# Cross-attention and feed-forward: ring users last in TensorE's slot with a lag of two, and mask and maximum of a head in fused VectorE operations with an additive mask tile

## The chip, the cores and the metric

The kernel runs on one core of a Trainium2 chip (trn2). The metric is the device time of one execution in microseconds (us); lower is better. A core has five engines with a queue each, worked off in order: TensorE (PE, with PEld for its weight loads), VectorE (DVE), ScalarE (ACT), GpSimd (POOL) and SyncE (SP), which issues the transfers. They wait for each other by semaphores.

## The reference

```python
x = x + attention(layernorm(x), ctx, ctx, mask, Wq, bq, Wk, bk, Wv, bv, Wo, bo)
x = x + ffn(layernorm(x), W1, b1, W2, b2)

def attention(q, k, v, mask, ...):                     # 16 heads of 32
    qh, kh, vh = heads(q, Wq, bq), heads(k, Wk, bk), heads(v, Wv, bv)
    scores = einsum('bhqd,bhkd->bhqk', qh, kh) / sqrt(32)
    scores = where(mask == 0, -1000000000.0, scores)
    out = einsum('bhqk,bhkd->bhqd', softmax(scores), vh)
    return out.transpose(0, 2, 1, 3).reshape(b, -1, 512) @ Wo.T + bo

def ffn(h, W1, b1, W2, b2):
    return relu(h @ W1 + b1) @ W2 + b2
```

x is (2, 2048, 512), ctx (2, 128, 512), the mask (2, 1, 2048, 128) of int32; all else is float32. The inner size of the feed-forward part is 2048.

## The kernel before

Tokens are worked in 8 blocks of 512 (4 tiles of 128), the two batches in turn. Matrices are split in a high and a low part, and each product of two of them is three matmuls (`three`, lines 455 to 457). First comes attention for all blocks, then the feed-forward part for all.

A block of attention has 16 units, numbered u = 4c + t: a group c of four heads, and in it the tile of 128 tokens t (in the code `divmod(u, 4)` gives c and j, and the j is at once the buffer of sc, pr and the bank). I call the four units of one c a quarter. TensorE's work is written in 16 slots, one to a unit: at the head of a quarter the scores of its 16 head and tile pairs into four banks (L504); in each slot a few steps of the "jobs", the q products of this block's groups 1 to 3, the q product of group 0 of the next block (q0) and the output products of the block before (o), as the table `STEPS` gives them (kind, which, first and last of 4 steps; a step is three matmuls of 512 columns); and the users of the ring.

The ring is two PSUM banks used in turn (`RING`). Its users are the transpose of a unit's scaled exponentials pr (`turn`, L515), the product of these with v (`p_v`, L525) in the slots `PV_SLOTS`, and the transposes of the next block's normalised x (`x_turn`, L483) in the slots `X_SLOTS`. Each waits until the user before the last has been read out: by pT on ScalarE (L683) for a turn, by oT_lo on VectorE (L784) for a p_v, by xT_lo on VectorE (L767) for an x. A unit's turn stands `LAG` = 3 slots behind the unit. In a slot, TensorE issues the scores, p_v, the turn, the job steps, and last the x transpose.

The softmax of a unit goes through four engines: VectorE copies the scores over a tile that GpSimd has filled with -1e9, where the mask allows (`copy`, L853), the copies one or two units ahead (`COPIES`); then takes the negated maximum of the four heads in one operation (L866); ScalarE computes exp for each head, with its row sum (L691); VectorE takes the reciprocal of the sums (`invert`, L841); GpSimd scales pr by it (L950); TensorE turns it. VectorE's loop over the units is:

```python
for u in range(UNITS):
    c, j = divmod(u, 4)
    for ahead in COPIES[j]:
        copy(blk, 4 * c + ahead)
    for t in STATS_SLOTS.get(u, ()):
        count(t, blk.at(16, 32))
    if not (blk.first and u == 0):
        invert(*blk.unit(u - 1))
    dve.wait_ge(masked, blk.at(UNITS, u + 1))
    dve.tensor_reduce(neg_max[:, j, :], sc[:, j], AX.X, ALU.max, negate=True).then_inc(maxed, 1)
    ...
        late(*blk.unit(u - 1))
```

`late` reads the job banks (q at L773, x2 = res at L778) and the x transposes of the slot before; `count` and `mean` are the layernorm statistics, GpSimd's `rstds` the root, `normalise` (L761) its use.

Of the kernel before, what the change touches and what calls it, by code (L numbers as in the profile page):

```python
# [38 lines left out]
B = 2  # L39
# [15 lines left out]
LAG = 3  # L55
STAGE = 3
EPS = 1e-5
MASKED = -1000000000.0
# [22 lines left out]
V_SLOTS = {1: 0, 2: 1}  # L81
# [91 lines left out]
def build(nc, x, ctxT, mask, wqT, bq, wkT, bk, wvT, bv, woT, bo, w1, b1, w2, b2, x2_dram, out):  # L173
    ctx = ExitStack()
    with ctx:
# [112 lines left out]
        masked = sem("masked")  # L288
# [13 lines left out]
        passed = sem("passed")  # L302

        zeroed = sem("zeroed")
        made = sem("made")
        filled = sem("filled")
# [38 lines left out]
        def _(sp):  # L345
# [24 lines left out]
            def attention(blk):  # L370
# [12 lines left out]
                if not blk.last:  # L383

                    wait(sp, masked, blk.at(UNITS))
                    sp.dma_start(mask_sb[:, 1 - b], mask_v[1 - b, blk.i + b]).then_inc(in_mask[1 - b], 16)
# [65 lines left out]
        def _(pe):  # L452
# [45 lines left out]
            def scores(blk, c):  # L498
                wait(pe, masked, blk.at(UNITS, TILES * c))
# [62 lines left out]
            def attention(blk):  # L562
                for u in range(UNITS):
# [5 lines left out]
                    if u in PV_SLOTS and not (blk.first and PV_SLOTS[u] == GROUPS - 1):  # L569
                        p_v(blk, PV_SLOTS[u], late_by=int(PV_SLOTS[u] == GROUPS - 1))  # L570
                    if blk.first and u == LAG:
                        pe.wait_ge(v_ready, B)
                    if not (blk.first and u < LAG):
                        turn(blk, u)
                    for kind, which, k0, k1 in STEPS[u]:
# [8 lines left out]
                        job_steps(blk.job(kind, which), JOB_BANK[blk.bank(kind, which)], kind, which, k0, k1, blk)  # L584
                    if u in X_SLOTS:
                        t = X_SLOTS[u]
                        x_turn(ring(blk, "x", t), t, blk.x_no(t) + 1)
                    if blk.first and u == 0:
                        k_product(2)
                        k_product(3)  # L590
                    if blk.first and u in V_SLOTS:
                        if u == min(V_SLOTS):
                            pe.wait_ge(in_v, 16)
                        v_product(V_SLOTS[u])

# [49 lines left out]
            pe.wait_ge(masked, UNITS * NB)  # L645
# [4 lines left out]
            turn(end, 2)  # L650
# [13 lines left out]
        def _(act):  # L664
# [21 lines left out]
            def exps(blk, u):  # L686
# [26 lines left out]
            def attention(blk):  # L713
                for u in range(UNITS):
                    if u in PV_SLOTS and blk.pv(u):
# [3 lines left out]
                    exps(blk, u)  # L719
# [28 lines left out]
        def _(dve):  # L748
# [68 lines left out]
            def late(blk, u):  # L817

                for kind, which, job, n in blk.jobs(u):
# [8 lines left out]
                if u in X_SLOTS:  # L828
                    t = X_SLOTS[u]
                    x_lo(blk.x_no(t), RING_BANK[RING.index(("x", t)) % 2], t, 1 - blk.b)  # L830
                if blk.first and u == 0:
                    k_out(2)
                    k_out(3)
                if blk.first and u in V_SLOTS:
                    v_out(V_SLOTS[u])
# [7 lines left out]
            def copy(blk, u):  # L843
# [4 lines left out]
                if c == 0:  # L848
                    dve.wait_ge(filled, blk.at(4, j + 1))
                if u == 0:  # L850
                    dve.wait_ge(in_mask[blk.b], blk.i * 16 + 16)
# [215 lines left out]
```

## Time and profile before

| | us |
|---|---|
| median of 3 runs | 1181.02 (1180.19 to 1181.83) |
| the profiled execution | 1182.14, its span 1180.2 |
| TensorE busy | 1099.3 |
| VectorE busy | 550.1 |
| ScalarE busy | 415.1 |
| GpSimd busy | 329.9 |

Attention lies in the first 450 us of the span and the feed-forward part behind it. Busy times are read stage by stage, since a stage without a full engine is set by waits. A row gives the start and length of an operation and, in brackets, how long its engine stood idle before it and what ended that. The next row's start may lie before the end of a row: operations of one engine overlap a little.

### The profile page before, as it was taken

The page shows a single profiled execution, that of the slowest core. Times are in us where ns is not written, and L with a number is a line of the kernel's source. Part 1 is how long each engine was busy: PE and PEld are TensorE (multiplying, and loading weights), DVE is VectorE, ACT ScalarE, POOL GpSimd, SP SyncE. Part 2 cuts the span into 40 slices and gives each one's busy share as a digit, 9 for nine tenths or more (in the row PEclk, how much of TensorE's full clock was granted, in tenths as well). Part 3 has the DMA queues.
Part 4 walks back from the last instruction along what each step waited for, and adds up shares of the span by engine and source line. Part 5 has one row for each costly group of instructions (what it writes and reads, how often), then busy time and mean ns, then how long its engine had stood idle before and what let it go on. Part 6 is the DMA issues. An engine that isn't in the chain of part 4 may idle for free.

```text
span 1180.2 us, 17570 instructions
## 1 busy us (share of the span) xinstructions
PE 1099.3 (93%) x5988; PEld 870.7 (74%) x5988; DVE 550.1 (47%) x1032; ACT 415.1 (35%) x1379; POOL 329.9 (28%) x340
## 2 busy tenths in 40 slices
PE   7778979888798978999999999999999999999998
PEld 6455657556565656888888888888888888888887
DVE  5657677686876763443323323323323323324212
ACT  2567777677787753111111111111111111111110
POOL 2354445353554566980200200200200200200100
PEclk9969999899998988999999999999999999999999
DMA  8010211212121323512002002101101101100100
GB/s 312 11 35 29 90 55 64 72 63 71 54 90 63 99 72 119 185 36 77 31 1 74 34 0 71 36 0 67 40 0 63 44 0 58 49 0 20 52 1 36
DMA packets 46182, 67.01 MB, mean 57 GB/s; under 512 B 4272, under 2 KB 17072, under 8 KB 46128
## 3 DMA queue, kind: packets, MB, share of 16 engines
q1 hardware_dynamic: 45696, 66.34, 17.0%
q8 instruction: 27, 0.44, 0.2%
q14 instruction: 27, 0.22, 0.1%
q10 hardware_dynamic: 432, 0.01, 0.0%
HBM read 49.56 MB, written 16.78 MB: 56 GB/s over the span
## 4 chain that ended last, share of the span: by engine, by line
PE 75%; DVE 11%; ACT 6%; issue 5%; DMA 1%; POOL 1%; DVEq 1%; SPq 0%; ACTq 0%
PE bank L455 22%; PE bank L456 22%; PE bank L457 22%; ACT pr L691 6%; PE bank L504 4%; DVE neg_max L866 3%; PE bank L483 3%; PE bank L515 2%; DVE xn L761 2%; DVE qT L773 1%; DVE xT_lo L767 1%; PE bank L525 1%; DVE sc L853 1%; DVE row_inv L841 1%; DVE stats L751 1%
## 5 line engine op out<-in xcount | busy, mean ns | idle before, releaser
L735 ACT ACTIVATE h_raw<-bank,b_col 128x512 f32<-128x512 f32 x128 | 88.2, 690 | 592.7 <-PE bank L457 592.7
L885 DVE CAST h_hi<-h_raw 128x512 fp32r<-128x512 f32 x128 | 65.0, 507 | 457.2 <-ACT h_raw L735 457.2
L691 ACT ACTIVATE pr<-sc,neg_max 128x128 f32<-128x128 f32 x512 | 198.9, 391 | 61.3 <-DVE neg_max L866 59.2
L455 PE MATMUL bank<-w_chunk,h_lo 128*128 128x512 f32 x512 | 200.5, 392 | 0.0
L455 PE MATMUL bank<-xT_hi,w_chunk 128*128 128x512 f32 x512 | 199.9, 390 | 0.0
L456 PE MATMUL bank<-xT_lo,w_chunk 128*128 128x512 f32 x512 | 199.5, 390 | 0.0
L457 PE MATMUL bank<-xT_hi,w_chunk 128*128 128x512 f32 x512 | 199.5, 390 | 0.0
L457 PE MATMUL bank<-w_chunk,h_hi 128*128 128x512 f32 x512 | 199.3, 389 | 0.0
L456 PE MATMUL bank<-w_chunk,h_hi 128*128 128x512 f32 x512 | 199.2, 389 | 0.0
L950 POOL TENSOR_TENSOR pr<-pr,row_inv 128x512 f32<-128x512 f32 x128 | 133.1, 1040 | 217.6 <-DVE row_inv L841 217.6
L941 POOL TENSOR_TENSOR res<-res,b_row 128x512 f32<-128x512 f32 x32 | 45.4, 1450 | 409.9 <-DMA res<-x_between 409.9
L515 PEld LDWEIGHTS bank<-ident,pr 128*128 128x128 f32 x512 | 63.6, 151 | 71.7 <-POOL pr L950 23.5
L515 PE MATMUL bank<-ident,pr 128*128 128x128 f32 x512 | 87.8, 299 | 29.5 <-DVE xT_lo L767 19.9
L853 DVE COPY_PREDICATED sc<-mask_sb,bank 128x512 f32<-128x512 int32 x128 | 90.9, 737 | 51.2 <-PE bank L504 51.1
L455 PEld LDWEIGHTS bank<-xT_hi,w_chunk 128*128 128x128 f32 x512 | 96.4, 188 | 19.9
L457 PEld LDWEIGHTS bank<-xT_hi,w_chunk 128*128 128x128 f32 x512 | 96.3, 188 | 20.1
L456 PEld LDWEIGHTS bank<-xT_lo,w_chunk 128*128 128x128 f32 x512 | 96.4, 188 | 19.9
L457 PEld LDWEIGHTS bank<-w_chunk,h_hi 128*128 128x128 f32 x512 | 96.1, 188 | 20.1
L456 PEld LDWEIGHTS bank<-w_chunk,h_hi 128*128 128x128 f32 x512 | 96.2, 188 | 19.6
L455 PEld LDWEIGHTS bank<-w_chunk,h_lo 128*128 128x128 f32 x512 | 96.1, 188 | 19.4
L889 DVE TENSOR_TENSOR h_lo<-h_raw,h_hi 128x512 fp32r<-128x512 f32 x128 | 101.3, 792 | 3.4
L691 ACT ACTIVATION_READ_ACCUMULATOR pr<-sc,neg_max 128x1 f32 x512 | 96.5, 188 | 0.0
(60 smaller groups left out, 1345.5 us busy)
## 6 DMA issues: line engine op xcount, KB each, us to landing
xn<-in_x SPq DMA_DIRECT2D x32, 256.0 KB, 2.6
res<-in_x SPq DMA_DIRECT2D x32, 256.0 KB, 2.8
x_between<-res SPq DMA_DIRECT2D x32, 256.0 KB, 2.0
xn<-x_between SPq DMA_DIRECT2D x32, 256.0 KB, 2.7
w_stage<-in_w SPq DMA_DIRECT2D x32, 256.0 KB, 3.6
res<-x_between SPq DMA_DIRECT2D x32, 256.0 KB, 3.1
out<-res SPq DMA_DIRECT2D x32, 256.0 KB, 2.2
mask_sb<-in_mask SPq DMA_DIRECT2D x8, 256.0 KB, 3.2
```

The source lines that it names most:

```text
L455: pe.matmul(out_ap, a_lo, b_hi, start=start, stop=False)
L456: pe.matmul(out_ap, a_hi, b_lo, start=False, stop=False)
L457: return pe.matmul(out_ap, a_hi, b_hi, start=False, stop=stop)
L504: last = pe.matmul(S_BANK[j][:, t * KEYS:(t + 1) * KEYS], qT[own, c % 2, t * P:(t + 1) * P], kT[own, c, blk.batch, :], start=True, stop=True)
L515: last = pe.transpose(dst[:, t * P:(t + 1) * P], pr[:, u % 4, t, :], ident[:, :])
L691: last = act.activation(pr[:, j, t, :], sc[:, j, t, :], ACT.Exp, bias=neg_max[:, j, t:t + 1], accum_out=row_sum[:, j, t:t + 1])
L735: act.activation(h_raw[:, m % 2, :], UP_BANK[m % 2][:, :], ACT.Relu, bias=b1_col[:, m:m + 1]).then_inc(relued, 1)
L853: dve.copy_predicated(sc[:, j], mask_sb[:, blk.b], S_BANK[j][:, :].rearrange("p (t k) -> p t k", k=KEYS)).then_inc(masked, 1)
L885: dve.tensor_copy(h_hi[:, m % 2, :], h_raw[:, m % 2, :]).then_inc(hi_done, 1)
L889: dve.tensor_tensor(h_lo[:, m % 2, :], h_raw[:, m % 2, :], h_hi[:, m % 2, :].bitcast(F32), ALU.subtract).then_inc(h_ready, 1)
L941: pool.tensor_tensor(res[:, t, :], res[:, t, :], row[:], ALU.add).then_inc(biased, 1)
L950: pool.tensor_tensor(pr[:, j], pr[:, j], row_inv[:, j, :].unsqueeze(2).to_broadcast([P, 4, KEYS]), ALU.mult).then_inc(scaled, 1)
```

## The change

Four things change. The lag is 2, and `p_v`, the turn and x stand last in TensorE's slot, behind the job steps; the tables of steps and slots are drawn up anew, with x transposes in slots 7, 8, 9 and 11 and p_v one slot earlier. Mask and maximum are one helper of four operations, each of which adds a mask tile to the negated scores of a head and takes the minimum; each is two instructions, since the accumulator is read by a second one; exp gets scale -1. The mask tile (-3e38 or 0) is made by GpSimd once a block from the integers, in place of four memsets. In VectorE's `late` oT_lo and xT_lo stand ahead of the jobs, and ScalarE does exp before the copies.

```diff
-LAG = 3
+LAG = 2
-MASKED = -1000000000.0
+MASKED = -3.0e38
 STEPS = {
-    0: [("q", 1, 0, 2)], 1: [("q", 1, 2, 4), ("q", 2, 0, 1)], 2: [("q", 2, 1, 4)], 3: [("o", 0, 0, 1)],
...
+    0: [("q", 1, 0, 1)], 1: [("q", 1, 1, 4)], 2: [("q", 2, 0, 2)], 3: [("q", 2, 2, 4), ("o", 0, 0, 1)],
...
-X_SLOTS = {6: 0, 7: 1, 8: 2, 9: 3}
+X_SLOTS = {7: 0, 8: 1, 9: 2, 11: 3}
-PV_SLOTS = {3: 3, 7: 0, 11: 1, 15: 2}
-STATS_SLOTS = {1: (0,), 2: (1,), 3: (2, 3)}
+PV_SLOTS = {2: 3, 6: 0, 10: 1, 14: 2}
+STATS_SLOTS = {0: 0, 1: 1, 2: 2, 3: 3}
-APPLY_SLOTS = {5: (0,), 6: (1,), 7: (2, 3)}
+APPLY_SLOTS = {5: 0, 6: 1, 7: 2, 9: 3}
...
+        mask_at = top[0]
         mask_sb = sb("mask_sb", [P, 2, TILES, KEYS], I32)
+        mask_bias = sb("mask_bias", [P, 2, TILES, KEYS], at=mask_at)
...
             def scores(blk, c):
-                wait(pe, masked, blk.at(UNITS, TILES * c))
+                wait(pe, maxed, blk.at(UNITS, TILES * c))
...
-                    if u in PV_SLOTS and not (blk.first and PV_SLOTS[u] == GROUPS - 1):
-                        p_v(blk, PV_SLOTS[u], late_by=int(PV_SLOTS[u] == GROUPS - 1))
-                    if blk.first and u == LAG:
-                        pe.wait_ge(v_ready, B)
-                    if not (blk.first and u < LAG):
-                        turn(blk, u)
                     for kind, which, k0, k1 in STEPS[u]:
...
+                    if blk.pv(u):
+                        p_v(blk, PV_SLOTS[u], late_by=int(PV_SLOTS[u] == GROUPS - 1))
+                    if not (blk.first and u < LAG):
+                        turn(blk, u)
...
             turn(end, 1)
             up(0, 1)
-            turn(end, 2)
             p_v(end, GROUPS - 1, late_by=1)
...
                     last = act.activation(pr[:, j, t, :], sc[:, j, t, :], ACT.Exp, bias=neg_max[:, j, t:t + 1],
-                                          accum_out=row_sum[:, j, t:t + 1])
+                                          scale=-1.0, accum_out=row_sum[:, j, t:t + 1])
...
             def late(blk, u):
+                if blk.pv(u):
+                    oT_low(blk, u)
+                if u in X_SLOTS:
+                    t = X_SLOTS[u]
+                    x_lo(blk.x_no(t), RING_BANK[RING.index(("x", t)) % 2], t, 1 - blk.b)
                 for kind, which, job, n in blk.jobs(u):
...
-                dve.copy_predicated(sc[:, j], mask_sb[:, blk.b],
-                                    S_BANK[j][:, :].rearrange("p (t k) -> p t k", k=KEYS)).then_inc(masked, 1)
+                for t in range(TILES):
+                    last = dve.tensor_tensor_reduce(
+                        sc[:, j, t, :], S_BANK[j][:, t * KEYS:(t + 1) * KEYS], mask_bias[:, blk.b, t, :],
+                        -1.0, 3.4e38, ALU.add, ALU.min, neg_max[:, j, t:t + 1])
+                last.then_inc(maxed, 1)
...
-                    dve.wait_ge(masked, blk.at(UNITS, u + 1))
-                    dve.tensor_reduce(neg_max[:, j, :], sc[:, j], AX.X, ALU.max, negate=True).then_inc(maxed, 1)
...
-            def fill(t):
-                pool.memset(sc[:, t], MASKED).then_inc(filled, 1)
+            def make_bias(blk):
+
+                pool.wait_ge(in_mask[blk.b], blk.i * 16 + 16)
+                pool.sem_inc(seen, 1)
+                pool.tensor_scalar(mask_bias[:, blk.b], mask_sb[:, blk.b], 0.0, MASKED, ALU.is_equal,
+                                   ALU.mult).then_inc(bias_made, 1)
...
-            for t in range(TILES):
-                fill(t)
             rstds(1)
+            make_bias(blocks_first[0])
             pool.wait_ge(in_wq, 16)
...
-                    if u > UNITS - TILES and not blk.last:
-                        fill(u - 1 - (UNITS - TILES))
-                    if u == 0 and not blk.first:
-                        fill(TILES - 1)
+                    if u == UNITS - 1 and not blk.last:
+                        make_bias(Block(blk.i + blk.b, 1 - blk.b))
```

TensorE, slots 7 and 8 of the second block, before (L515 is a turn, L483 an x transpose, L504 the scores, L525 a p_v; the three lines of `three` are a job step):

```order
L483 MATMUL bank<-ident,xn 128x128 x4
L525 MATMUL bank<-pT,v_sb 32x512 x4
L515 MATMUL bank<-ident,pr 128x128 x4
L455 MATMUL bank<-xT_hi_73,wq_lo 128x512
L456 MATMUL bank<-xT_lo_74,wq_hi 128x512
L457 MATMUL bank<-xT_hi_73,wq_hi 128x512
L483 MATMUL bank<-ident,xn 128x128 x4
L504 MATMUL bank<-kT,qT 128x128 x16
L515 MATMUL bank<-ident,pr 128x128 x4
```

The same place after, from the last job step of slot 7 to the second x transpose:

```order
L459 MATMUL bank<-xT_hi_73,wq_hi 128x512
L517 MATMUL bank<-ident,pr 128x128 x4
L485 MATMUL bank<-ident,xn 128x128 x4
L506 MATMUL bank<-kT,qT 128x128 x16
L457 MATMUL bank<-wo_hi,oT_lo 128x512
L458 MATMUL bank<-wo_lo,oT_hi 128x512
L459 MATMUL bank<-wo_hi,oT_hi 128x512
L517 MATMUL bank<-ident,pr 128x128 x4
L485 MATMUL bank<-ident,xn 128x128 x4
```

The first x transpose stood two ring users ahead of a turn, with p_v between; it now stands at the end of slot 7, and the next x has the whole of slot 8, scores and a job step, between it and the first.

VectorE at the head of the third quarter of the second block, before (L853 the copy, L866 the maximum, L767 xT_lo):

```order
L853 COPY_PREDICATED sc<-mask_sb,bank 128x512 x2
L841 RECIPROCAL row_inv<-row_sum 128x4
L866 TENSOR_REDUCE neg_max<-sc 128x4
L773 TENSOR_SCALAR qT<-bank,bq_col 128x512
L767 TENSOR_TENSOR xT_lo_66<-bank,xT_hi_65 128x4x128
L853 COPY_PREDICATED sc<-mask_sb,bank 128x512
```

The same place after, from the last pair of the eight that stand for units 8 and 9:

```order
L856 ISA sc,neg_max<-bank,mask_bias 128x128
L856 ISA neg_max 128x1
L845 RECIPROCAL row_inv<-row_sum 128x4
L768 TENSOR_TENSOR xT_lo_66<-bank,xT_hi_65 128x4x128
L774 TENSOR_SCALAR qT<-bank,bq_col 128x512
L856 ISA sc,neg_max<-bank,mask_bias 128x128
L856 ISA neg_max 128x1
```

xT_lo has moved ahead of q, and ahead of both stand eight pairs in place of two copies, the maximum being in the pairs.

## Rows read from the trace of the kernel before

**Rows 1.** Windows: stretch, length, busy time (count) by engine, granted clock, DMA, GB/s.

```profile
core 0: us, PE busy (x) PEld busy (x) DVE busy (x) ACT busy (x) POOL busy (x), PEclk, DMA share, GB/s
0.00:24.00 24.00, 17.63 (x100) 15.32 (x101) 11.70 (x21) 4.50 (x7) 8.48 (x18) 0.93 0.97 338
138.00:188.60 50.60, 42.94 (x340) 31.11 (x340) 37.78 (x77) 38.21 (x153) 24.61 (x27) 0.97 0.22 69
240.30:292.20 51.90, 44.40 (x336) 32.32 (x336) 37.81 (x77) 38.46 (x153) 24.62 (x27) 0.93 0.20 66
394.10:450.00 55.90, 42.28 (x316) 29.59 (x317) 38.51 (x76) 38.64 (x153) 33.80 (x35) 0.87 0.30 92
450.00:1180.20 730.20, 726.11 (x3262) 601.13 (x3260) 237.19 (x407) 105.83 (x166) 114.54 (x104) 1.00 0.13 43
```

**Rows 2.** Windows, the third quarter of the block from 240.30.

```profile
266.00:280.60 14.60, 12.22 (x90) 9.34 (x89) 9.21 (x18) 9.46 (x35) 5.40 (x5) 0.83 0.22 72
```

**Rows 3.** Timeline of VectorE: start us, length us, then operation, [idle before].

```profile
242.04 1.37 DVE L853 COPY_PREDICATED sc<-mask_sb,bank 128x512 f32<-128x512 int32 x2 [1.18 <-PE bank L504]
...
252.99 1.37 DVE L853 COPY_PREDICATED sc<-mask_sb,bank 128x512 f32<-128x512 int32 x2
...
268.23 1.35 DVE L853 COPY_PREDICATED sc<-mask_sb,bank 128x512 f32<-128x512 int32 x2 [3.45 <-PE bank L504]
269.48 0.16 DVE L841 RECIPROCAL row_inv<-row_sum 128x4 f32<-128x4 f32 x1
269.56 0.65 DVE L866 TENSOR_REDUCE neg_max<-sc 128x4 f32<-128x512 f32 x1
270.13 0.74 DVE L773 TENSOR_SCALAR qT<-bank,bq_col 128x512 f32<-128x512 f32 x1
270.79 0.68 DVE L767 TENSOR_TENSOR xT_lo<-bank,xT_hi 128x512 fp32r<-128x512 f32 x1
...
282.04 1.37 DVE L853 COPY_PREDICATED sc<-mask_sb,bank 128x512 f32<-128x512 int32 x2 [1.29 <-PE bank L504]
...
293.69 0.75 DVE L853 COPY_PREDICATED sc<-mask_sb,bank 128x512 f32<-128x512 int32 x1 [0.93 <-PE bank L504]
```

**Rows 4.** Timeline of TensorE in the same block.

```profile
263.40 0.65 PE L515 MATMUL bank<-ident,pr 128*128 128x128 f32 x4 [2.53 <-DVE xT_lo L767]
...
271.60 1.11 PE L483 MATMUL bank<-ident,xn 128*128 128x128 f32 x4 [2.38 <-DVE xT_lo L767]
...
280.56 1.17 PE L504 MATMUL bank<-kT,qT 32*128 32x128 f32 x32
...
288.84 1.06 PE L525 MATMUL bank<-pT,v_sb 128*32 128x512 f32 x8
289.84 0.66 PE L515 MATMUL bank<-ident,pr 128*128 128x128 f32 x4
290.25 0.48 PE L455 MATMUL bank<-wo_hi,oT_lo 128*128 128x512 f32 x1
...
290.80 0.39 PE L457 MATMUL bank<-wo_hi,oT_hi 128*128 128x512 f32 x1
291.03 0.40 PE L455 MATMUL bank<-wo_hi,oT_lo 128*128 128x512 f32 x1
```

**Rows 5.** Timeline of ScalarE: exp of two units, and pT.

```profile
284.06 0.40 ACT L691 ACTIVATE pr<-sc,neg_max 128x128 f32<-128x128 f32 x1 [1.10 <-DVE neg_max L866]
...
285.62 0.57 ACT L683 ACTIVATE pT<-bank 128x512 f32<-128x512 f32 x1
286.56 0.40 ACT L691 ACTIVATE pr<-sc,neg_max 128x128 f32<-128x128 f32 x1 [0.37 <-DVE neg_max L866]
```

**Rows 6.** Timeline of GpSimd: a scaling, and the root behind it.

```profile
254.50 1.04 POOL L950 TENSOR_TENSOR pr<-pr,row_inv 128x512 f32<-128x512 f32 x1 [1.03 <-DVE row_inv L841]
...
255.78 1.02 POOL L937 TENSOR_TENSOR rstd<-rstd,minus_half 128x4 f32<-128x4 f32 x1
```

**Rows 7.** Timeline of the start: GpSimd's first split of wq, and TensorE's first job.

```profile
13.49 0.62 POOL L928 TENSOR_SCALAR wq_hi<-wq_raw 128x512 fp32r<-128x512 f32 x1 [4.33 <-DMA wq_raw<-in_wqT]
...
18.38 0.66 PE L455 MATMUL bank<-xT_hi,wq_lo 128*128 128x512 f32 x1 [3.02 <-issue]
```

More of the change, by code:

```diff
@@ L287, in build @@
         wq_ready = sem("wq_ready")
-        masked = sem("masked")
         maxed = sem("maxed")
@@ L302, in build @@
         passed = sem("passed")
+        seen = sem("seen")
         zeroed = sem("zeroed")
         made = sem("made")
-        filled = sem("filled")
+        bias_made = sem("bias_made")
         scaled = sem("scaled")
@@ L383, in attention @@
                 if not blk.last:
-                    wait(sp, masked, blk.at(UNITS))
+                    wait(sp, maxed, blk.at(UNITS))
                     sp.dma_start(mask_sb[:, 1 - b], mask_v[1 - b, blk.i + b]).then_inc(in_mask[1 - b], 16)
@@ L584, in attention @@
                         job_steps(blk.job(kind, which), JOB_BANK[blk.bank(kind, which)], kind, which, k0, k1, blk)
+                    if blk.first and KV_SLOTS.get(u) == "k":
+                        k_product(2)
+                        k_product(3)
+                    if blk.first and KV_SLOTS.get(u) == "v":
+                        pe.wait_ge(in_v, 16)
+                        v_product(0)
+                        v_product(1)
+                    if blk.first and u == LAG:
+                        pe.wait_ge(v_ready, B)
+                    if blk.pv(u):
+                        p_v(blk, PV_SLOTS[u], late_by=int(PV_SLOTS[u] == GROUPS - 1))
+                    if not (blk.first and u < LAG):
+                        turn(blk, u)
                     if u in X_SLOTS:
@@ L587, in attention @@
                         x_turn(ring(blk, "x", t), t, blk.x_no(t) + 1)
[L588 to L594, printed above, removed]
             all_pairs(pe, attention)
@@ L644, in _ @@
             turn(end, 0)
-            pe.wait_ge(masked, UNITS * NB)
+            pe.wait_ge(maxed, UNITS * NB)
             pe.wait_ge(x_out, FFN_X)
@@ L714, in attention @@
                 for u in range(UNITS):
-                    if u in PV_SLOTS and blk.pv(u):
+                    exps(blk, u)
+                    if blk.pv(u):
                         oT_out(blk, u)
@@ L718, in attention @@
                         pT_out(blk, u)
-                    exps(blk, u)
                     if u in X_SLOTS:
@@ L827, in late @@
                         q_out(job, JOB_BANK[n], 0, blk.at(UNITS, TILES * (GROUPS - 1)))
[L828 to L831, printed above, removed]
+                if blk.first and KV_SLOTS.get(u) == "k":
                     k_out(2)
                     k_out(3)
-                if blk.first and u in V_SLOTS:
-                    v_out(V_SLOTS[u])
+                if blk.first and KV_SLOTS.get(u) == "v":
+                    v_out(0)
+                    v_out(1)
             def invert(blk, u):
@@ L860, in attention @@
                         copy(blk, 4 * c + ahead)
-                    for t in STATS_SLOTS.get(u, ()):
-                        count(t, blk.at(16, 32))
+                    if u in STATS_SLOTS:
+                        count(STATS_SLOTS[u], blk.at(16, 32))
                     if not (blk.first and u == 0):
                         invert(*blk.unit(u - 1))
-                    dve.wait_ge(masked, blk.at(UNITS, u + 1))
-                    dve.tensor_reduce(neg_max[:, j, :], sc[:, j], AX.X, ALU.max, negate=True).then_inc(maxed, 1)
-                    for t in STATS_SLOTS.get(u, ()):
-                        mean(blk.at(TILES, TILES + t), t)
+                    if u in STATS_SLOTS:
+                        mean(blk.at(TILES, TILES + STATS_SLOTS[u]), STATS_SLOTS[u])
                     if not (blk.first and u == 0):
                         late(*blk.unit(u - 1))
-                    for t in APPLY_SLOTS.get(u, ()):
-                        normalise(t, blk.at(1, 2))
-                    if u in PV_SLOTS and blk.pv(u):
-                        oT_low(blk, u)
+                    if u in APPLY_SLOTS:
+                        normalise(APPLY_SLOTS[u], blk.at(1, 2))
             all_pairs(dve, attention)
```

7 lines of the change are left out of this document (3 added, 4 removed), and 6 rows, old and new, of the table STEPS.

## The prediction

> **What bounds the kernel now.** I read the windows of the program first. From 450 us to the end the feed-forward part keeps TensorE busy for 726.11 of 730.20 us at full clock [rows 1]; nothing in that part is edited, so the change can only act on the attention part before it. There a block of 512 tokens takes 50.60 to 51.90 us, and no engine is full: in the block from 240.30 TensorE is busy for 44.40 us, VectorE 37.81, ScalarE 38.46, GpSimd 24.62 [rows 1]. A stage with no full engine is set by waits, so I went on to the timelines of that block.
>
> A block is 16 units in 4 quarters (one quarter is the four units of a head group, and starts with the scores of that group). VectorE's first masked copy of each quarter starts at 242.04, 252.99, 268.23, 282.04 and 293.69 [rows 3], so the quarters last 10.95, 15.24, 13.81 and 11.65 us, 51.65 in all. The two middle ones are the long ones. In them TensorE stands still for 2.53 us ahead of a transpose of pr and for 2.38 us ahead of a transpose of x, each time until VectorE has written xT_lo and so emptied the ring bank [rows 4]. The clock belongs to the same place: the granted clock over 266.00 to 280.60 is 0.83 of 2.4 GHz [rows 2], directly behind the first of these gaps.
>
> A second limit is a loop between two engines. Exp of a unit starts at 284.06 and of the next at 286.56, 2.50 us later, having waited 0.37 us for neg_max [rows 5]: the maximum of unit u+1 stands in VectorE's queue behind the reciprocal of unit u, which needs exp of unit u. The exps of a unit and one copy pT fill only 284.06 to about 286.1.
>
> **The price of the four fused operations.** Before, a unit costs VectorE a copy and a maximum. Two copies fill 268.23 to 269.48, so 0.63 us each of the queue; the maximum fills 269.56 to 270.13, 0.57 us; together 1.20 us [rows 3]. Each row lasts about 0.09 us longer than the distance to the next start: the reciprocal lasts 0.16 us but is followed after 0.08 [rows 3]. So an operation takes its duration less 0.09 from the queue. After, a unit is four times a pair: the add with minimum over 128 columns, and a read of the accumulator. Nothing in the trace is this pair. The nearest row for the first is xT_lo, 512 columns from PSUM and SBUF, 0.68 us; 128 columns have 384 fewer, and at one column per 0.96 GHz cycle that is 0.40 less. That rate is an estimate from the rows: 0.68 us over 512 columns leaves 0.15 us fixed, about what the tiny reciprocal of 4 columns takes (0.16). So 0.28 us, or 0.19 of the queue. The second is like the reciprocal, 0.08 to 0.10. I take a pair P = 0.285 us and a unit T = 1.14, 0.06 less than before. The bounds: P = 0.27 (0.19 + 0.08); and if the read waits until the first operation has ended, 0.28 + 0.09 = 0.37, T = 1.48; if nothing overlaps, 0.28 + 0.17 = 0.45, T = 1.8. I take the low side because every VectorE and ScalarE row here, small or large, overlaps its follower by 0.09 us.
>
> The Trainium skill, "VectorE: DVE Perf Modes", section "Rules for kernel authors", speaks against this change: do not fuse for speed, make operations few; here two become eight. Its section "The DRAIN you can't avoid" says that the next operation starts only when the pipe is empty. The reciprocal followed after half its duration contradicts the strong reading of that.
>
> **The new cycle, quarter by quarter.** I set t = 0 where the first fused operation of a quarter starts and follow the chain that ends last, with these steps: scores start to first VectorE operation 1.48 (280.56 to 282.04 [rows 3, 4]); xT_lo or oT_lo start to TensorE 0.81 (270.79 to 271.60 [rows 3, 4]); a transpose 0.41, a p_v 1.00, a job step of three matmuls 0.78 where it begins a run and 0.69 inside one (289.84 to 290.25, 288.84 to 289.84, 290.25 to 291.03, and one matmul each 0.23 from 290.80 to 291.03 [rows 4]); an op of 512 columns 0.60 to 0.66 of VectorE's queue [rows 3].
> Quarter 0: VectorE has 4T of fused work, then four statistics, x2, q, three reciprocals and means, 4.4 us, ahead of oT_lo, which now comes in the slot after its p_v; then 0.8, a transpose 0.4 and 1.5: 4T + 7.1 = 11.7. Before, TensorE was dense here and took 10.95: 0.7 lost.
> Quarter 1: the reciprocal of unit 3 at 2T lets GpSimd scale and then make rstd, which takes it from 254.50 to 256.80 [rows 6], 2.3 us, with 0.5 for the two hand-overs; the first normalise starts at 2T + 2.8. Then it, a unit, x2, another normalise, and oT_lo: 3T + 5.2. Then 0.8, a transpose, the x transpose 0.45 and 1.5: 3T + 8.3 = 11.7. Before 15.24: 3.5 gained. This is where the change pays: x moves out of slot 6, and no ring bank waits for xT_lo.
> Quarter 2: x 1 needs xT_lo of x 0. That stands behind two fused units: 2T + 0.1, + 0.8 = 3.2 us, while TensorE has work until 0.8. The gap of 2.4 us is still there. Then TensorE is dense: 2T + 10.55 = 12.8. Before 13.81: 1.0 gained, of which part is the clock.
> Quarter 3: x 3 now comes in slot 11 instead of 9, and q0 of slot 13 needs its xT_lo, again behind two fused units: 2T + 0.9 = 3.2, a new gap of 2.4 us; then seven steps, transposes and p_v: 2T + 10.4 = 12.7. Before 11.65: 1.0 lost.
> Sum 11T + 36.35 = 48.9 us at full clock. ScalarE is never last: its exps of a unit and its copy need 2.0 us, and the maxima are ready one or two units ahead, so the 2.50 us loop is gone, and VectorE's queue and TensorE's gaps are late next.
>
> To compare, the clock must be added. 51.90 us at 0.93 and 50.60 at 0.97 [rows 1] make 0.33 us for each hundredth. The five blocks from 138.00 to 394.10 [rows 1] mean 51.2 us; two are like the one at 0.97 and three like the one at 0.93, so 5.4 hundredths or 1.8 us of clock. TensorE's gaps are as many and as long as before, so I leave those 1.8 in: 50.7. A block gains 0.5 us, seven blocks' worth (six, and the first and the last by half) 3.7 us.
>
> **The ends.** Start: GpSimd makes the mask tile before it splits wq, and so waits for the mask's DMA, queued behind wq. Before, the split starts at 13.49 when wq lands, and the first job at 18.38 follows the split's end [rows 7]. 0.26 MB at the 338 GB/s of the start [rows 1] is 0.8 us, and the operation 0.6 like wq_hi [rows 7]: 1.5 us lost, all on the path. The four memsets that go were hidden in the wait of 4.33 us [rows 7]. End of attention: one transpose less, and p_v comes earlier: 1.2 us gained. In the last block GpSimd also prepares weights, and two slots of slack instead of three cover less; before it takes 55.90 us [rows 1]. I set 0 for it and keep 2 us for the range. The mask tile of later blocks is 0.6 us on GpSimd in slot 15 in place of four memsets; its DMA has had a whole block to land, and VectorE needs it only after the next scores: nothing. The scale of -1 in exp: nothing.
> Sum against the profiled execution (span 1180.20, time 1182.14): - 3.7 + 1.5 - 1.2 = - 3.4. The median of the runs is 1181.02, so 1177.6. I give **1178 us**, its own range 1168 to 1187: one microsecond of error in a block's chain is 7 us.
>
> **The rivals.** (1) The pair costs more. Every 0.01 us of P is 0.44 us a block and 3.1 us of the whole; from P = 0.30 on the kernel is slower than before. With P = 0.37, the read held until the first operation has ended, it is 0.085 more, 26 us: 1204. For it: the accumulator's value exists only at the end of the first operation, and this operation is in no row. Against it: ScalarE's four exps, each with its read, fill 284.06 to 285.62, 0.39 us each [rows 5], no more than the 0.40 that one row lasts. (2) No overlap at all, P = 0.45: 51 us, 1229. The skill's DRAIN rule read strictly would give this. (3) The clock stays up, as TensorE's gaps of quarter 2 and 3 lie apart where before two came within 8 us: 1.8 us of seven blocks, 1165. Against it: the gaps are as long as those behind which the clock was low. (4) The change does not do what it says, because TensorE waits for a scaled pr in place of the ring: the reciprocal of the last unit of a group stands behind two fused units, 2.3 us, then 0.25 + 1.1 on GpSimd; TensorE reaches that transpose at 3.0. This gap of 0.7 to 1.3 us is in the sums above already, so it sharpens (1) and is no case of its own.
>
> **How the numbers follow.** Forecast 0.53; (1) 0.26; (2) 0.06; (3) 0.15. A measurement of this kernel can tell 0.2% from no change, 2.4 us, so faster means below 1178.7 and slower above 1183.4. The forecast's range has about half of its chance below, 0.18 within, 0.08 above. Faster 0.27 + 0.15 = 0.42, same 0.18, slower 0.08 + 0.32 = 0.40. Cases of both signs hold most of the chance, so the range goes from 1163, the clock at full, to 1206, the pair at 0.37.
>
> **What would show it.** The fused row 0.28 us and its read 0.17 to 0.19, four pairs in 1.14 us; quarters near 11.7, 11.7, 13.5 and 13; TensorE idle about 2.4 us ahead of the second x transpose and ahead of q0, both until xT_lo; nearly no wait of exp for neg_max but at the start of a quarter; first job near 19.9. If exps still wait for neg_max in every unit, or if the pairs lie 0.35 us apart, the forecast is wrong.

## The result, and the profile after

The changed kernel takes 1149.82 us (median, 1148.88 to 1150.99), beside 1180.61 us for the kernel before in the same comparison (1176.18 to 1181.83). The ratio is 0.975, interval 0.9723 to 0.9777: 31 us faster. The forecast was 1178 with a range from 1163 to 1206, so the time lies 13 us below the range. That the kernel would be faster was forecast; that it would be so much faster was in none of the cases.

The windows of the changed kernel by block, to set beside [rows 1] (each line: window, its length, then busy time of TensorE, its weight loads, VectorE, ScalarE and GpSimd with the count of records, the granted clock, the DMA share and GB/s):

```profile
27.55:81.76 54.21, 45.02 (x304) 29.56 (x305) 31.44 (x170) 35.04 (x146) 25.12 (x26) 0.87 0.08 26
81.76:128.54 46.78, 41.99 (x336) 30.21 (x336) 31.69 (x171) 38.21 (x156) 26.40 (x24) 1.00 0.19 58
128.54:176.15 47.61, 42.17 (x338) 30.13 (x337) 32.41 (x172) 37.81 (x152) 25.10 (x23) 1.00 0.22 74
176.15:223.48 47.33, 42.18 (x337) 30.14 (x336) 32.39 (x172) 37.76 (x152) 25.10 (x23) 1.00 0.22 73
223.48:271.06 47.58, 42.16 (x338) 30.13 (x337) 32.41 (x172) 37.75 (x152) 25.12 (x23) 1.00 0.23 73
271.06:318.45 47.39, 42.18 (x338) 30.12 (x337) 32.41 (x172) 37.78 (x152) 25.10 (x23) 1.00 0.23 72
318.45:365.54 47.09, 42.23 (x337) 30.12 (x336) 32.31 (x172) 37.78 (x152) 25.10 (x23) 1.00 0.23 74
```

From the third to the seventh block the mean is 47.4 us, beside 51.2 before, and the granted clock is 1.00 in each, where it was 0.93 to 0.97. The profiled span goes from 1180.2 to 1149.2. It splits at the first scores of the blocks: they start 3.7 us later than before (27.55, before 23.89), the first two blocks take 13.1 us less, the next five 19.2 less, and everything from the last block's scores to the end 2.4 less (783.7 against 786.1). That is the 31.0.

One quarter start on VectorE, in the timeline (start, length, engine, line, operation, tiles, shape, and in brackets the idle time ahead of it and what ended it), which answers to the copies and the maximum of [rows 3]:

```profile
248.15 0.29 DVE L856 CUSTOM_DVE_ANT_0 sc<-bank,mask_bias 128x128 f32<-128x128 f32 x1 [1.90 <-PE bank L506]
248.36 0.08 DVE L856 DVE_READ_ACCUMULATOR2_ANT neg_max<- 128x1 f32 x1
248.36 0.29 DVE L856 CUSTOM_DVE_ANT_0 sc<-bank,mask_bias 128x128 f32<-128x128 f32 x1
248.58 0.08 DVE L856 DVE_READ_ACCUMULATOR2_ANT neg_max<- 128x1 f32 x1
...
249.84 0.17 DVE L845 RECIPROCAL row_inv<-row_sum 128x4 f32<-128x4 f32 x1
249.93 0.66 DVE L768 TENSOR_TENSOR xT_lo<-bank,xT_hi 128x512 fp32r<-128x512 f32 x1
250.51 0.74 DVE L774 TENSOR_SCALAR qT<-bank,bq_col 128x512 f32<-128x512 f32 x1
```

Eight pairs fill 248.15 to 249.84, so a pair is 0.211 us of the queue and a unit T = 0.845, where 1.14 was predicted and 1.20 stood before. The read of the accumulator starts in the same hundredth as the next fused operation: it is in the trace with 0.08 us, but the next operation does not start later for it.

The loop of [rows 5] is gone, as predicted. Exp of the first unit of a quarter still waits for neg_max, the next starts 2.03 us later and without a wait:

```profile
226.30 0.40 ACT L692 ACTIVATE pr<-sc,neg_max 128x128 f32<-128x128 f32 x1 [2.11 <-DVE neg_max L856]
...
228.33 0.39 ACT L692 ACTIVATE pr<-sc,neg_max 128x128 f32<-128x128 f32 x1
```

TensorE's gaps in the block from 223.48, beside [rows 4] (its busy stretches that began after an idle time):

```profile
228.88 0.63 PE L517 MATMUL bank<-ident,pr 128*128 128x128 f32 x4 [0.82 <-POOL pr L955]
...
242.20 1.07 PE L527 MATMUL bank<-pT,v_sb 128*32 128x512 f32 x8 [0.62 <-ACT pT L684]
...
250.72 0.65 PE L485 MATMUL bank<-ident,xn 128*128 128x128 f32 x4 [1.58 <-DVE xT_lo L768]
262.87 0.49 PE L457 MATMUL bank<-xT_hi,wq_lo 128*128 128x512 f32 x1 [1.58 <-DVE xT_lo L768]
```

The two gaps that the forecast named are where it put them, ahead of the second x transpose and ahead of q0, both until xT_lo. They are 1.58 us and not 2.4: two units of fused work stand in front of xT_lo, and each is 0.3 us cheaper than predicted, which is most of the difference.

### The profile page after: what moved, and what is told of

Its sections match the earlier page's. It is cut to its first block, busy times and chain, and to the rows that moved or that the text cites. A ratio compares the mean times of both kernels' runs of the same rounds, so it can differ in the third digit from the quotient of the medians.

```text
span 1149.2 us, 18308 instructions
## 1 busy us (share of the span) xinstructions
PE 1082.6 (94%) x5988; PEld 855.1 (74%) x5988; DVE 502.2 (44%) x1800; ACT 409.4 (36%) x1379; POOL 332.7 (29%) x316
## 4 chain that ended last, share of the span: by engine, by line
PE 73%; issue 10%; POOL 9%; DVE 4%; DMA 2%; ACT 1%; SPq 0%; POOLq 0%; DVEq 0%
PE bank L457 22%; PE bank L459 22%; PE bank L458 22%; POOL pr L955 6%; DVE sc L856 2%; PE bank L485 2%; PE bank L506 2%; PE bank L517 2%; POOL res L942 1%; PE bank L527 1%; DMA wq_raw<-in_wqT 1%; DMA w_stage<-in_w 1%; POOL mask_bias L948 1%; PE bank L535 1%; POOL rstd L938 0%
## 5 line engine op out<-in xcount | busy, mean ns | idle before, releaser
L856 DVE CUSTOM_DVE_ANT_0 sc<-bank,mask_bias 128x128 f32<-128x128 f32 x512 | 115.5, 285 | 71.0 <-PE bank L506 68.9
L517 PEld LDWEIGHTS bank<-ident,pr 128*128 128x128 f32 x512 | 60.7, 144 | 72.0 <-issue 32.2
L517 PE MATMUL bank<-ident,pr 128*128 128x128 f32 x512 | 82.6, 285 | 23.0 <-POOL pr L955 14.7
```

Source lines behind the costliest of these rows:

```text
L517: last = pe.transpose(dst[:, t * P:(t + 1) * P], pr[:, u % 4, t, :], ident[:, :])
L856: last = dve.tensor_tensor_reduce(sc[:, j, t, :], S_BANK[j][:, t * KEYS:(t + 1) * KEYS], mask_bias[:, blk.b, t, :], -1.0, 3.4e38, ALU.add, ...
```

## The experiments

The theory after the result: the gain is the price of the fused unit, which stands some eleven times in the chain of a block, and behind it the clock; the order is worth little by itself. The rival: the order (lag two, ring users last, x in other slots) is the gain and the price is hidden.

**Each part alone.** The fused operations and the mask tile in the old order:

```diff
-LAG = 2
+LAG = 3
-PV_SLOTS = {2: 3, 6: 0, 10: 1, 14: 2}
+PV_SLOTS = {3: 3, 7: 0, 11: 1, 15: 2}
-X_SLOTS = {7: 0, 8: 1, 9: 2, 11: 3}
+X_SLOTS = {6: 0, 7: 1, 8: 2, 9: 3}
... (all tables and the order in each slot as in the kernel before)
```

> One part alone: the four fused operations of a unit and the additive mask tile, in the old order (lag three, jobs last, x in slots 6 to 9, the old tables). Measured so far: before 1180.6, after 1149.8, a unit of fused work 0.845 us against 1.20 before. Theory A (the unit's price is the gain, 11 units a block in the chain, seven blocks): 0.355 x 77 = 27 us less than before, 3 us given back at the start, so 1156 to 1158; exp waits for neg_max at quarter starts only and the clock is near 1.00. Theory B (the order is the gain): the price is hidden by TensorE's ring waits as before, so 1180 to 1184, with the two gaps of about 2.4 us still there and the clock at 0.93 to 0.97.

Measured: 1150.22 us, ratio 0.9753 (0.9725 to 0.9780), the same as the whole change, 6 us below the theory's range and 30 below the rival's. And the new order with the old copy, maximum and memsets:

> The other part alone: the new order and tables with lag two, but masked copy, maximum and GpSimd's memsets as before. Theory A: against the changed kernel 0.355 x 77 = 27 us more, 3.5 us less at the start, so 1173; if the clock falls with the longer gaps (2T of 1.20 makes the gaps ahead of the second x transpose and of q0 2.3 us), 12 us more, 1185. Theory B: 1146 to 1150.

Measured: 1195.23 us, ratio 1.0143 (1.0107 to 1.0179). That is 10 us above even the theory's figure with a fallen clock. The order alone is 15 us slower than before, and 45 us slower than with the fused operations. So the fused operations, with the mask tile that they need, are the whole gain. They bring 30 us in the old order and 45 us in the new one; the order costs 15 us without them and nothing with them. Three blocks at full clock show how. Quarter by quarter, the changed kernel, then the old order with fused operations, then the new order with the old operations:

```profile
223.48:235.43 11.95, 10.83 (x84) 7.57 (x84) 9.02 (x47) 8.98 (x37) 5.82 (x6) 1.00 0.23 68
235.43:246.64 11.21, 10.07 (x83) 6.92 (x82) 8.45 (x42) 9.13 (x38) 7.16 (x8) 1.00 0.06 24
246.64:258.79 12.15, 10.57 (x91) 7.90 (x90) 8.52 (x43) 10.22 (x41) 6.07 (x6) 1.00 0.25 65
258.79:271.06 12.27, 10.69 (x85) 7.74 (x84) 6.41 (x40) 9.43 (x38) 6.07 (x5) 1.00 0.37 129
```

```profile
222.75:233.23 10.48, 10.48 (x84) 7.54 (x83) 7.87 (x44) 8.25 (x35) 5.37 (x5) 1.00 0.24 76
233.23:246.67 13.44, 10.22 (x87) 7.41 (x86) 11.26 (x49) 10.90 (x47) 9.15 (x9) 1.00 0.12 41
246.67:259.05 12.38, 10.10 (x86) 7.29 (x85) 7.80 (x42) 9.09 (x33) 5.40 (x5) 1.00 0.26 85
259.05:269.42 10.37, 10.37 (x84) 7.62 (x84) 6.33 (x40) 9.68 (x43) 4.99 (x5) 1.00 0.29 102
```

```profile
300.33:313.32 12.99, 10.69 (x85) 7.66 (x84) 9.91 (x23) 8.87 (x38) 6.73 (x7) 1.00 0.21 61
313.32:326.24 12.92, 10.05 (x83) 6.92 (x82) 10.05 (x18) 9.36 (x40) 6.94 (x8) 1.00 0.05 20
326.24:339.76 13.52, 11.08 (x91) 7.80 (x90) 10.24 (x19) 10.22 (x41) 5.39 (x5) 1.00 0.19 58
339.76:352.12 12.36, 10.68 (x84) 7.75 (x83) 8.06 (x16) 9.05 (x37) 5.55 (x7) 1.00 0.37 129
```

At full clock the new order gains 2.2 us in quarter 1 (13.44 to 11.21), as x leaves slot 6, and gives 1.5 and 1.9 back in quarters 0 and 3: 47.6 against 46.7 us. What evens it out is the clock: in the old order most blocks with fused operations had 0.90 or 0.96 (47.9 to 49.1 us), and none of the new order's six was below 1.00. In the new order with the old operations, the block shown (51.8 us) is the only one of six at full clock; the others had 0.94 and took 53.9 to 54.6 us. Against the 47.4 of the changed kernel 4.4 us of a block are thus waits at full clock, and 2 to 3 more come with the clock. The block shown also tells what lag two wants. TensorE and ScalarE there:

```profile
309.22 1.07 PE L525 MATMUL bank<-pT,v_sb 128*32 128x512 f32 x8 [2.14 <-ACT pT L682]
...
321.60 1.07 PE L525 MATMUL bank<-pT,v_sb 128*32 128x512 f32 x8 [2.01 <-ACT pT L682]
```

```profile
304.41 0.40 ACT L690 ACTIVATE pr<-sc,neg_max 128x128 f32<-128x128 f32 x1 [3.33 <-DVE neg_max L868]
306.94 0.40 ACT L690 ACTIVATE pr<-sc,neg_max 128x128 f32<-128x128 f32 x1 [0.41 <-DVE neg_max L868]
```

Two exps still start 2.53 us apart, the loop of [rows 5]; with one slot of slack less, p_v then waits 2 us for pT. In the changed kernel, without the loop, the longest wait for pT in a block is 0.62 us: the shorter lag is afforded there, and not here.

**The unit made dearer.** Tiny reciprocals ahead of each unit's fused operations, four in one kernel and two in the other:

```diff
                 dve.sem_inc(passed, 1)
+                for n in range(4):
+                    dve.reciprocal(spare[:, j, n, :], minus_half[:])
                 for t in range(TILES):
... (and the tile `spare`)
```

> The changed kernel with four tiny reciprocals (four columns each, about 0.085 us of the queue each) ahead of the fused operations of each unit: a unit takes 0.845 + 0.34 = 1.185 us of VectorE, as before the change and near what was predicted (1.14). Theory A: 0.34 x 77 = 26 us, 1176. If besides the clock falls with the gaps (1.58 us now, 2.26 then), up to 12 us more: 1188, with granted clocks of 0.93 to 0.97 in the blocks. If the unit's time is hidden and the order is the gain: 1150 to 1154.

> The changed kernel with two tiny reciprocals ahead of each unit's fused operations, half of e4_unit_dearer_034. In that run four of them took 0.255 us of VectorE's queue together (a unit lay 1.10 us behind the one before) and a block at full clock went from 47.5 to 50.4 us, 11.4 us per us of the unit. Theory (a straight line): a unit of 0.98, blocks of 49.0 us at full clock, 1149.8 + 0.135 x 11.4 x 7 = 1161. If the clock falls with the gaps of 1.85 us as it did in half of the blocks of that run: 1163 to 1167. Rival (the cost comes only above some price of the unit): 1150 to 1154.

Measured: 1176.37 us (1175.24 to 1179.9) and 1161.01 us. The four take less than the 0.34 us expected. A unit with four, from its first row to the next unit's:

```profile
253.43 0.37 DVE L857 RECIPROCAL spare<-minus_half 128x4 f32<-128x4 f32 x4 [2.18 <-PE bank L507]
253.72 0.26 DVE L859 CUSTOM_DVE_ANT_0 sc<-bank,mask_bias 128x128 f32<-128x128 f32 x1
...
254.54 0.36 DVE L857 RECIPROCAL spare<-minus_half 128x4 f32<-128x4 f32 x4
```

So T = 1.11 and 1.10 (in the next unit), with two 0.97 to 0.98. Blocks at full clock take 47.4, 49.0 and 50.4 us for T = 0.845, 0.975 and 1.10: 11.8 us per us of the unit, with the middle point on the line. The prediction's chain has 11T. On this line a unit of 1.20, the price of the old copy and maximum, gives a block of 51.6 us (an estimate), and the block at full clock with them took 51.8, though its waits stand in other places: little is left for the memsets that went as well and were not tested apart. This is the slope of the new order; in the old order nothing varied the unit by itself. The kernel with two met its expectation of 1161. The one with four met 1176 in part by luck: 0.255 us of a unit at this slope are 21 us over seven blocks, where 26 were expected of 0.34, and the rest of the 26.6 measured goes with blocks whose clock fell. At T = 1.10, close to the 1.14 of the forecast, the kernel is thus close to the 1178 of the forecast. The two gaps until xT_lo grow to 2.05 and 2.12 us, and the clock is 1.00 in two of the seven blocks after the first and 0.88 to 0.97 in the others, where a block takes 51.3 us and more:

```profile
239.09:289.50 50.41, 42.41 (x338) 30.03 (x337) 36.41 (x236) 37.87 (x152) 25.14 (x24) 1.00 0.22 69
289.50:341.32 51.82, 44.06 (x338) 31.12 (x337) 36.44 (x236) 37.89 (x152) 25.18 (x23) 0.97 0.21 66
```

**Without minimum and read.** Plain adds in place of the fused operations (the scores are not negated, the maximum is left out, exp has no scale of -1, and the mask value is -30):

```diff
-                    last = dve.tensor_tensor_reduce(
-                        sc[:, j, t, :], S_BANK[j][:, t * KEYS:(t + 1) * KEYS], mask_bias[:, blk.b, t, :],
-                        -1.0, 3.4e38, ALU.add, ALU.min, neg_max[:, j, t:t + 1])
+                    last = dve.tensor_tensor(sc[:, j, t, :], S_BANK[j][:, t * KEYS:(t + 1) * KEYS],
+                                             mask_bias[:, blk.b, t, :], ALU.add)
... (and exp's scale, the mask value, and neg_max set to 0 once)
```

> The changed kernel with four plain adds of 128 columns per unit (PSUM and SBUF to SBUF, no minimum and no read of an accumulator) in place of the four fused operations; the maximum is left out and the mask value is -30. It prices the read by itself. Theory: the read takes nothing of VectorE's queue, so the adds lie 0.21 us apart as the fused operations do, and the time stays at 1149 to 1151. Rival (the read takes part of the 0.2115 us, as the prediction had it with 0.08): the adds lie 0.13 us apart and the time is 1124 to 1128 (0.33 us of a unit by 77).

Measured: 1142.27 us, between theory and rival. The eight adds of a quarter start:

```profile
229.53 1.68 DVE L857 TENSOR_TENSOR sc<-bank,mask_bias 128x128 f32<-128x128 f32 x8 [2.18 <-PE bank L506]
231.12 0.17 DVE L846 RECIPROCAL row_inv<-row_sum 128x4 f32<-128x4 f32 x1
```

Eight adds fill 1.59 us, 0.199 each, against 0.211 for the pair. So the read, together with the minimum and the sign, costs 0.012 us of the queue, far from the 0.08 put for the read. That is 0.05 us of a unit, or 0.6 a block by the slope; the six blocks after the first took 0.8 less each. The medians lie 7.6 us apart, the profiled spans 10.0 (1139.2 against 1149.2), and half of that is not explained by the unit: the start gave 1.4 and the first block 3.4, at a clock of 1.00 instead of 0.87. Why that clock stayed up is open.

**The start.** GpSimd's first mask tile behind the split of wq:

```diff
-            make_bias(blocks_first[0])
             pool.wait_ge(in_wq, 16)
             for k in range(KC // 2, KC):
                 split(wq_raw[:, k, :], wq_hi[:, k, :], wq_lo[:, k, :], wq_split, 2 * (k - KC // 2))
             pool.wait_ge(wq_split, KC)
+            make_bias(blocks_first[0])
```

> The changed kernel with GpSimd's first mask tile made after the split of wq instead of ahead of it. If the 2.13 us operation and the wait for the mask's transfer stand on the path of the first job: first job back near 18.4 us (21.15 in the changed kernel), the whole 2.8 to 3.7 us less, 1146.1 to 1147.0. If the first fused operation now waits for the mask tile instead, or the first block has slack for it, 1148.5 to 1150.

Measured: 1145.34 us, ratio 0.9720 (0.9693 to 0.9747), 4.5 us less than the change as it stood, a little more than the 2.8 to 3.7 expected. GpSimd and the first matmul of the first job in the changed kernel, to set beside [rows 7]:

```profile
14.96 2.13 POOL L948 TENSOR_SCALAR mask_bias<-mask_sb 128x512 f32<-128x512 int32 x1 [5.89 <-DMA mask_sb<-in_mask]
17.16 0.62 POOL L929 TENSOR_SCALAR wq_hi<-wq_raw 128x512 fp32r<-128x512 f32 x1
```

```profile
21.15 0.77 PE L457 MATMUL bank<-xT_hi,wq_lo 128*128 128x512 f32 x1 [5.89 <-issue]
21.72 0.63 PE L458 MATMUL bank<-xT_lo,wq_hi 128*128 128x512 f32 x1
```

And in the kernel with the tile behind the split:

```profile
18.13 1.94 POOL L948 TENSOR_SCALAR mask_bias<-mask_sb 128x512 f32<-128x512 int32 x1 [0.22 <-POOL wq_lo L931]
```

```profile
18.01 0.47 PE L457 MATMUL bank<-xT_hi,wq_lo 128*128 128x512 f32 x1 [2.67 <-issue]
18.32 0.39 PE L458 MATMUL bank<-xT_lo,wq_hi 128*128 128x512 f32 x1
```

The first job starts 3.1 us earlier, the first scores 5.6 (21.91 against 27.55). The other 2.5 us are the clock: in the changed kernel TensorE runs the whole first job with matmuls about 0.43 us apart, at half clock; here they are 0.23 apart. The idle time ahead of the job (5.89 us there, 2.67 here) does not decide this by itself: with the old operations in the new order (`e2_order_old_ops`) 2.98 us of it were followed by all twelve matmuls at half clock, in a kernel below with the start of this one (`e8_invert_first`) 2.99 us by none. So what sets the clock of the first job is open, and a part of these 2.5 us may belong to the profiled execution alone. The time keeps 4.5 us. The first tile now lies beside TensorE's job and is not waited for. In both kernels the second block's tile is, at that block's first fused operation; this is the changed kernel:

```profile
83.33 0.29 DVE L856 CUSTOM_DVE_ANT_0 sc<-bank,mask_bias 128x128 f32<-128x128 f32 x1 [1.71 <-POOL mask_bias L948]
```

No run shows what this one wait costs.

**TensorE's order in the slot.** p_v and the transpose of pr at the front of the slot again, lag two and all else kept:

> The changed kernel with TensorE's p_v and transpose of pr at the front of their slot again (lag two and all else as in it). Theory: with two slots of lag the transpose then comes before GpSimd has scaled pr (exp, reciprocal and 1.05 us of scaling after the slot begins), so TensorE waits for pr in most slots, and 1160 to 1185 us result. Rival (the place in the slot is of no account, since a slot's job steps are short): 1148 to 1152.

Measured: 1204.99 us, ratio 1.0219 (1.0186 to 1.0253), 55 us slower than the changed kernel, 20 us beyond the end of what was expected. Its blocks take 55 to 57.5 us at 0.88 to 0.94, and in the six behind the first TensorE waits twelve times for a scaled pr, 30.3 us in all, up to 2.9 at once. So lag two needs the ring users last. Ring users last with a lag of three was not run.

**The two gaps of 1.58 us.** The trace shows xT_hi of x 0 ready 0.75 us before the first fused operation of the quarter, while VectorE is idle 1.90 us for the scores. So xT_lo fits in front of the fused operations, on top of the repaired start:

```diff
                 for u in range(UNITS):
                     c, j = divmod(u, 4)
+                    if u in (8, 12):
+                        late_x(blk, u - 1)
                     for ahead in COPIES[j]:
                         copy(blk, 4 * c + ahead)
... (`late` leaves these two out; the start as in `e3_bias_after_split`)
```

> The kernel with the mask tile behind the split (1145.3 us), and VectorE's xT_lo of units 7 and 11 ahead of the fused operations of units 8 and 12 instead of behind them. In its trace TensorE stands 1.58 us ahead of the second x transpose and 1.59 us ahead of q0 in every block, both until that xT_lo; VectorE itself waits 1.90 and 2.31 us for the scores just before, and xT_hi is there 0.75 and 0.56 us before the first fused operation. Theory (these two gaps are path): both go, up to 3.2 us in each of seven blocks, 1123 us, clock 1.00. Rival (another wait ends just behind: the transpose of pr behind GpSimd, or the delay of the first fused operation by what is left of 0.6 us): 1135 to 1145.

Measured: 1132.92 us, ratio 0.9616 (0.9579 to 0.9653), 12.4 us less than with the start repaired alone, between the theory (1123) and the rival (1135 to 1145). A block takes 45.7 us instead of 47.4. The two gaps are gone, and two smaller ones stand in their place, of 0.34 us for pT and 0.63 us for xT_lo ahead of the third x transpose, so about half of the 3.2 us a block is kept. VectorE now:

```profile
236.56 0.69 DVE L768 TENSOR_TENSOR xT_lo<-bank,xT_hi 128x512 fp32r<-128x512 f32 x1 [1.18 <-ACT xT_hi L672]
237.28 0.29 DVE L860 CUSTOM_DVE_ANT_0 sc<-bank,mask_bias 128x128 f32<-128x128 f32 x1
```

In addition, the reciprocal of a group's last unit ahead of the next group's fused operations:

> The kernel of e5_xlo_first, and in addition VectorE's reciprocal of the last unit of a group ahead of the next group's fused operations at every quarter start. The scaled pr of that unit comes about 1.7 us earlier, so TensorE's wait of 0.82 us for pr in quarter 0 goes, and with it what would be late next behind the removed xT_lo waits. Theory: 3 to 8 us less than e5_xlo_first. Rival (the slot's transpose is not on the path, or exp of unit 4c is delayed): within 2 us of e5_xlo_first.

Measured: 1131.36 us, ratio 0.9607 (0.9574 to 0.9640), 1.6 us less, as the rival had it, and the runs of the two kernels overlap: the wait of 0.8 us for pr goes, and others take its place.

Last, both repairs in the old order, with xT_lo of unit 7 in front:

> The same two repairs in the old order: e1_fused_old_order with the first mask tile behind the split of wq, and with the xT_lo of unit 7 ahead of the fused operations of unit 8 (x stays in slots 6 to 9, lag three). In e1_fused_old_order TensorE stands 2.28 us for that xT_lo, and blocks take 46.3 to 46.7 us at full clock, 47.9 at 0.96 and 49.1 at 0.90. Theory (with cheap units the order is worth little, and what is left of it is the clock): the start gives 4.5 us, the gap 2.3 us a block, and the clock stays at 1.00 as the longest gap is gone: 1150.2 - 4.5 - 16 = 1130, less up to 8 us for the clock, so 1122 to 1130, as good as e5_xlo_first (1132.9) or better. Rival (lag two and the new slots are worth something of their own): 1138 to 1146.

Measured: 1129.75 us, ratio 0.9557 (0.9541 to 0.9573), 51 us faster than the kernel before and 20 faster than the changed one, at the upper end of the 1122 to 1130 expected; two of its six blocks after the first had a clock of 0.96, the others 1.00. It is the fastest of the study; beside the two others of 1131 to 1133 us its lead is within what their runs spread. The fused operations, the tile behind the split and one moved xT_lo are enough; the new order and lag two are not needed.

## Why the prediction was wrong

**The step that failed is the price of the pair.** The prediction put it so: the fused operation takes 0.19 of the queue, "the second is like the reciprocal, 0.08 to 0.10", P = 0.285, with a lower bound of 0.27. The first half held within 0.01: an add takes 0.199, and the fused row lasts 0.29, where 0.28 was predicted. The second half did not: the read with the minimum costs 0.012, since the 0.08 us of its row lie under the next fused operation. P is 0.211, below the lower bound. At 11 terms and four pairs a unit, 0.295 us of T are 3.2 us a block and 23 us over seven, most of what was missing. The bound was no bound: it added to the operation a room for the read that the read need not have, and nothing in the profile before excluded that. The nearest pattern there was ScalarE's, and it would have misled. Behind the first row of [rows 5] stand:

```profile
284.37 0.18 ACT L691 ACTIVATION_READ_ACCUMULATOR pr<-sc,neg_max 128x1 f32 x1
284.46 0.39 ACT L691 ACTIVATE pr<-sc,neg_max 128x128 f32<-128x128 f32 x1
```

The read starts 0.31 us behind its exp and the next exp 0.09 behind the read: by these starts the read takes 0.09 us of ScalarE's queue, just what the prediction took for VectorE. On VectorE the next fused operation starts together with the read. The two engines differ here, and only a run of the pair could tell.

**The chain was right in its slope and short in its constant.** 11T was predicted, 11.8 measured. But 47.4 less 11 times 0.845 leaves 38.1, where 36.35 was put. With the measured T the quarters come out at 10.5, 10.8, 12.2 and 12.1; the trace has 11.95, 11.21, 12.15 and 12.27. Quarters 2 and 3 hold to 0.2. The miss is above all quarter 0, 1.4 us: the turn there waits 0.82 us for pr, and 0.30 for oT_lo, which the chain through the statistics did not hold. That these waits are the 1.4 us is not shown, since taking the first away gave only 1.6 us of the whole (`e8_invert_first`). Against the 50.7 us forecast for a block, the 47.4 measured are made up of 3.2 less for the price, 1.7 more for the constant and 1.8 less for the clock. The last two nearly cancel, and that is luck: with a pair of 0.285 a block at full clock would have taken 50.9 us by the measured slope (an estimate), close to the forecast's figure and reached by another sum. The list of signs gave 13.5 and 13 for quarters 2 and 3, where the sums give 12.8 and 12.7.

**The clock.** The prediction left 1.8 us a block in, "TensorE's gaps are as many and as long as before", and gave the clock that stays up 0.15 as rival (3). It stayed at 1.00 in six blocks, and the two named gaps were shorter, 1.58 us. The size of the unit bears on it in the profiled executions: with T = 0.845 no block of those six is below 1.00, with 0.975 three are at 0.97 and with 1.10 four are below; the mean clock of the whole span goes the same way over all runs (0.985 to 0.987, 0.980 to 0.987, 0.975 to 0.984). Which gaps decide it is not settled, and in the old order the clock fell in some blocks and not in others that were alike. By the prediction's own rate 1.8 of the 3.8 us that a block gained are this term, and 2.0 the chain.

**The start** was set at 1.5 us and cost 3.7. The first job starts 2.8 us later than before. The mask operation was priced at 0.6 after wq_hi, the nearest row in shape; it takes 2.13 us. Its row reads int32 where wq_hi reads f32, and its two operations are others (a comparison and a product); which of these makes it dear is open. The wait for the mask's transfer ends 1.5 us later than the one for wq before (14.96 against 13.49), where 0.8 was put, and the split behind it took 0.9 us less than before. The rest of the 3.7 us is the clock: twelve matmuls of the first job at half clock instead of eight. The path, through the transfer, the tile and the split, was as predicted. For later blocks the same operation was priced at 0.6 and takes 1.94.

**The last block** was set at 0 and the end at -1.2; together they gave -2.4.

**The rivals.** (1) and (2), the dearer pair, are excluded by the pitch of 0.211 us. (4), a turn that waits for a scaled pr, is there with 0.82 us in quarter 0, within the 0.7 to 1.3 that it gave; the prediction says that it is in its sums, but the sum of quarter 0 does not hold it. (3), the clock that stays up, came true in the six blocks after the first, beside the cheap pair that no case had. That the order pays in quarter 1 was right at full clock (2.2 us of the 3.5); that it is "where the change pays" was not, since quarters 0 and 3 take it back.

**The fused form.** The Trainium skill, "VectorE: DVE Perf Modes", "Rules for kernel authors", advises against fusing for speed, and for few operations. Here fusing gave 30 us by itself, though two operations of a unit became eight. By the strict reading of the section "The DRAIN you can't avoid" of that page of the Trainium skill a pair would have been 0.45 us, by the prediction's estimate from rows. The trace has 0.211: operations of this kernel start 0.08 us before the row ahead of them ends, and the read starts together with the next.

## What to carry to other kernels

Before a price that stands many times in a chain is put into a sum, ask of each of its instructions whether it takes room in the queue or only has a length, and let the lower bound be the sum without it; a like pattern on another engine, as ScalarE's exp and read here, does not settle it. Where the head of a stage leaves an engine idle for its input, look what already lies ready for that engine behind the new work: here two operations of 0.66 us a block, moved into idle times of 1.9 and 2.3 us, gave 12 us in all. A price and an order are tested apart: the order here cost 15 us without the cheap operations and was worth nothing with them.

## What the runs showed of the hardware

A fused add and minimum of 128 columns from PSUM and SBUF, with its accumulator read, takes 0.211 us of VectorE; the same add without minimum and read takes 0.199. Operations of four columns take 0.06 to 0.07 us of the queue when they follow each other (0.255 for four). On ScalarE the read behind an exp starts 0.31 us after it, and the next exp 0.09 us after the read. GpSimd's comparison and product on 512 int32 columns into f32 takes 1.94 to 2.13 us, beside 0.62 for the first operation of the split on 512 columns of f32. And the first job of twelve matmuls at the start ran wholly at half clock after 5.89 us without work, and wholly at full clock after 2.67; but 2.98 us were once followed by twelve at half clock and 2.99 us once by none, so the length of the idle time alone did not decide it. Twelve at half clock took 2.5 us more than at full.
